# Six shared tiles instead of eight between attention and the routed experts

### Which function is being tuned?

```python
h = einsum('bhid,oi,od->bho', x, weighted_sum, weight)      # 4 x 512 tokens
h = concatenate([h, txt], axis=1)                           # 4 x 1024 tokens, 256 wide
h = h + attention(layernorm(h), w_qkv, w_proj, q_gain)      # 16 heads, 4 kv heads, causal
n = layernorm(h)
shared = gelu(n @ Wfc_s + bfc_s) @ Wproj_s + bproj_s        # every token, hidden 1024
p, i = top_k(softmax(n @ Wr), 2);  gate = p / sum(p)        # 2 of 8 experts
routed = sum over e of (gelu(n @ Wfc[e] + bfc[e]) @ Wproj[e] + bproj[e]) * gate[:, e]
out = h + shared + routed
```

### Which lines change?

FRONT goes from 8 to 6, so BACK goes from 8 to 10. The whole of `PLAN` is ordered anew; only its end is shown. `TAIL` is now 28 lines instead of 36, and routing of the last tokens (`c_slots.7`) stands one tile earlier in it. The last six chunks, which were asked for in two threes in tile 5, are asked for together at the start of tile 5, which is now the last front tile. The front rows are combined during the first back tiles alone, and nothing of them follows the last `finish`.

```diff
-FRONT = 8
+FRONT = 6
 BACK = FT - FRONT
...
 x_turn.1
--
 c_rms.7
-c_slots.6 c_rms_apply.7
--
--
--
--
+c_rms_apply.7
+-
+-
+c_scatter.6
 -
 c_turn.7.0
 c_project.7.0
 c_turn.7.1
-c_project.7.1 c_scatter.6 c_norm.7 c_norm_apply.7
+c_project.7.1
+c_norm.7 c_norm_apply.7
 -
 -
 c_turn2.7.0
--
-c_logits.7.0
-c_turn2.7.1
-c_logits.7.1 c_top2.7
--
+c_logits.7.0 c_turn2.7.1 c_logits.7.1 c_top2.7
 c_slots.7
--
--
 r_tiles.0
 -
 -
+-
+c_scatter.7
+-
+-
+-
 r_gates.0
-c_scatter.7
+-
 r_rows.0
...
         chunks_at = {(-1, 0): (0, 4), (0, 0): (4, 7), (0, 1): (7, 10), (1, 0): (10, 13), (1, 1): (13, 16), (2, 0): (16, 18),
-                     (2, 1): (18, 20), (4, 0): (20, 23), (4, 1): (23, 26), (5, 0): (26, 29), (5, 1): (29, 32)}
+                     (2, 1): (18, 20), (4, 0): (20, 23), (4, 1): (23, 26), (5, 0): (26, 32)}
...
-            sp.wait_ge(hx_step, 4 * (n + 1))
-            sp.dma_start(rows_of(out_rows, n), hx[:, n % 2]).then_inc(hx_out[n % 2], 16)
+            if n < FRONT:
+                sp.wait_ge(hx_step, 4 * (n + 1))
+                sp.dma_start(rows_of(out_rows, n), hx[:, n % 2]).then_inc(hx_out[n % 2], 16)
...
         for n in range(BACK):
-            if n >= 2:
+            if 2 <= n < FRONT:
                 pool.wait_ge(hx_step, 4 * (n - 1))
-            gather_rows(2 * n, n)
+            if n < FRONT:
+                gather_rows(2 * n, n)
...
-            if t > LASTS:
+            if LASTS < t <= LASTS + FRONT:
                 combine_front(t - LASTS - 1)
         finish(*half_index(TILES - 1), "back")
-        combine_front(FRONT - 1)
+        if FRONT == BACK:
+            combine_front(FRONT - 1)
```

More of the change, by code:

```diff
@@ L87 @@
 a_norm.0 a_norm_apply.0 a_turn.0.0 a_qkv.0.0 a_qkv.0.1 a_turn.0.1 a_qkv.0.2 a_qkv.0.3 a_squares.0 a_v.0 a_rotary.0 a_scale.0 a_pack_q.0 a_pack_k.0 a_q.0.0 a_q.0.1 a_q.0.2 a_q.0.3 a_k.0.0 a_k.0.1
-a_norm.1 a_norm_apply.1 m_mix.2.0
+a_norm.1 a_norm_apply.1
+w_load.0
 a_turn.1.0
-a_qkv.1.0 a_qkv.1.1 a_turn.1.1
-a_qkv.1.2 a_qkv.1.3 a_squares.1
-w_load.0 a_v.1 m_mix.2.1
--
-a_rotary.1
--
-a_scale.1 w_load.1 m_mix.2.2 a_pack_q.1
--
+a_qkv.1.0
+a_qkv.1.1 a_turn.1.1
+a_qkv.1.2 a_qkv.1.3
+a_squares.1 m_mix.2.0 a_v.1 a_rotary.1
@@ L98 @@
+m_mix.2.1
+m_mix.2.2
+a_scale.1 w_load.1
+a_pack_q.1
 a_pack_k.1
--
-a_q.1.0 a_q.1.1 w_split.0
-a_q.1.2 a_q.1.3
+w_split.0 a_q.1.0 a_q.1.1
+a_q.1.2 w_split.1 a_q.1.3 w_load.2
 a_k.1.0 a_k.1.1
-w_load.2
--
-c_rms.0
-m_mix.2.3 c_rms_apply.0 a_norm.2
--
-c_turn.0.0 a_norm_apply.2 a_norm.3
--
[L110 to L119, removed]
@@ L120 @@
-a_rotary.2 m_mix.4.0
--
[L122 to L128, removed]
--
[L130 to L133, removed]
--
--
-c_slots.0 w_split.5 a_pack_q.3
-c_rms.1
--
-w_split.6 m_mix.4.2 a_pack_k.3
-a_q.3.0 w_store.5 a_q.3.1 c_rms_apply.1
--
--
-c_scatter.0 c_turn.1.0 w_load.7
-c_project.1.0 w_split.7
@@ L230 @@
-a_k.6.1
--
[L232 to L236, removed]
--
[L238 to L246, removed]
--
-c_project.5.1 c_norm.5 w_load.31 w_split.30 w_load.32
--
+-
+-
+m_mix.2.3 c_rms.0
+c_rms_apply.0
+a_norm.2 c_turn.0.0
+a_norm_apply.2
@@ new lines @@
+w_split.2 w_load.3
+c_project.0.0 w_split.3 a_turn.2.0
+c_turn.0.1 a_qkv.2.0 a_norm.3 w_load.4
+c_project.0.1 c_norm.0 a_qkv.2.1
+c_norm_apply.0 w_split.4
+a_turn.2.1
+a_qkv.2.2 w_load.5
+a_norm_apply.3 a_qkv.2.3
+-
+a_squares.2
+-
+a_turn.3.0 c_turn2.0.0 a_v.2
+-
+a_rotary.2 a_scale.2
+a_pack_q.2 a_pack_k.2 w_store.4
+w_load.6
+a_qkv.3.0
+w_split.5 a_qkv.3.1
+a_turn.3.1 c_logits.0.0
+a_q.2.0 a_qkv.3.2 w_split.6
+a_q.2.1 c_turn2.0.1
+a_qkv.3.3 a_q.2.2
+a_squares.3 w_store.5 c_logits.0.1
+a_v.3 a_q.2.3
@@ new lines @@
+c_top2.0 a_k.2.0 w_load.7 a_rotary.3 a_k.2.1
+m_mix.4.0
+-
+w_load.8 c_slots.0 a_scale.3 w_split.7
+w_store.6 w_load.9
+m_mix.4.1
+a_pack_q.3 w_split.8
+a_pack_k.3 a_q.3.0 w_store.7 c_rms.1 m_mix.4.2
+c_rms_apply.1
+a_q.3.1
+a_q.3.2
+c_turn.1.0 w_split.9 w_store.8 a_q.3.3 w_load.10
+c_project.1.0
+c_turn.1.1 w_load.11 c_scatter.0 w_split.10
+w_store.9 c_project.1.1
+c_norm.1 a_k.3.0 a_k.3.1
+-
+c_norm_apply.1
+-
+c_turn2.1.0
+c_logits.1.0 c_rms.2
+m_mix.4.3 c_rms_apply.2 a_norm.4 w_load.12
+c_turn2.1.1 a_norm_apply.4 a_norm.5
@@ new lines @@
+w_store.10
+w_split.11
+c_logits.1.1 a_turn.4.0 c_turn.2.0
+a_qkv.4.0
+a_qkv.4.1 c_project.2.0 c_top2.1
+w_split.12 a_turn.4.1 c_slots.1
+w_store.11 a_qkv.4.2 c_scatter.1
+a_qkv.4.3 w_load.13 a_norm_apply.5
+a_squares.4 c_turn.2.1
+w_split.13
+a_v.4 a_turn.5.0 w_store.12 c_project.2.1
+c_norm.2 w_store.13
+m_mix.6.0 a_rotary.4
+-
+-
+a_scale.4 a_qkv.5.0 a_pack_q.4 w_load.14
+c_norm_apply.2 w_load.15 a_qkv.5.1
+a_pack_k.4 a_turn.5.1
+a_qkv.5.2 w_split.14
+a_qkv.5.3 c_turn2.2.0
+a_squares.5 a_q.4.0 a_v.5
@@ new lines @@
+w_store.14
+a_q.4.1 a_q.4.2
+a_q.4.3 w_load.16 c_logits.2.0 a_rotary.5
+a_k.4.0 w_split.15 a_scale.5 m_mix.6.1
+-
+a_k.4.1
+a_pack_q.5
+c_turn2.2.1 w_store.15 w_load.17
+a_pack_k.5 w_split.16
+a_q.5.0 c_rms.3 w_split.17
+a_q.5.1 c_logits.2.1 w_load.18 c_top2.2
+a_q.5.2 w_store.16 m_mix.6.2 c_rms_apply.3 w_load.19
+-
+c_slots.2 w_split.18 w_store.17
+c_turn.3.0
+a_q.5.3 a_k.5.0 w_store.18 w_split.19
+c_project.3.0
+c_scatter.2
+c_turn.3.1
+c_project.3.1 w_load.20 c_norm.3 a_k.5.1
+c_norm_apply.3
@@ new lines @@
+w_store.19
+-
+c_turn2.3.0
+-
+m_mix.6.3 c_logits.3.0 c_rms.4 c_rms_apply.4
+a_norm.6 w_load.21 c_turn2.3.1 a_norm_apply.6
+a_norm.7
+w_split.20
+w_split.21 a_turn.6.0
+w_load.22 w_load.23 c_logits.3.1 a_qkv.6.0
+c_top2.3 c_turn.4.0 a_qkv.6.1
+a_turn.6.1 w_store.20 a_norm_apply.7
+c_slots.3 a_qkv.6.2 a_qkv.6.3
+c_scatter.3 a_squares.6
+a_v.6
+w_store.21
+a_rotary.6 w_split.22
+a_turn.7.0 c_project.4.0
+a_qkv.7.0 w_load.24 c_turn.4.1 w_store.22 w_split.23
+a_qkv.7.1 c_project.4.1 w_load.25
+c_norm.4 a_scale.6 c_norm_apply.4 a_turn.7.1
@@ new lines @@
+w_store.23 a_qkv.7.2
+-
+a_pack_q.6 w_split.24 a_qkv.7.3
+w_store.24
+a_pack_k.6 a_q.6.0
+a_q.6.1 a_squares.7 c_turn2.4.0
+a_v.7
+a_q.6.2
+a_rotary.7 c_logits.4.0 w_load.26
+c_turn2.4.1
+-
+w_split.25 a_q.6.3 w_load.27
+a_k.6.0 a_scale.7 a_k.6.1
+a_pack_q.7 a_pack_k.7 c_logits.4.1 w_store.25
+w_split.26
+-
+w_load.28
+a_q.7.0 a_q.7.1 c_top2.4
+w_split.27 w_store.26
+a_q.7.2 c_rms.5 w_load.29
+-
+c_slots.4 c_rms_apply.5 a_q.7.3 w_store.27
+w_split.28 a_k.7.0 w_load.30
+w_store.28
+-
+a_k.7.1 c_turn.5.0 w_split.29
@@ L250 @@
+w_load.31 c_project.5.0
+c_turn.5.1
+c_scatter.4 w_store.29
+c_project.5.1 c_norm.5 w_split.30 w_load.32
 c_norm_apply.5
-c_rms.6
+-
 -
 c_turn2.5.0 w_split.31
-c_logits.5.0
--
[L256 to L262, removed]
--
[L264 to L274, removed]
@@ L275 @@
-w_store.34 w_store.35
-x_load.0 c_logits.6.1 c_top2.6 x_load.1
-x_turn.0
+w_store.30 c_logits.5.0
+c_rms.6
+c_turn2.5.1 w_store.31
+c_rms_apply.6 c_logits.5.1
+c_top2.5 w_load.33
+w_split.32
+c_slots.5
+c_scatter.5
+c_turn.6.0
+c_project.6.0 w_load.34 w_store.32
+c_turn.6.1 w_split.33
+c_project.6.1 c_norm.6
+w_store.33
+-
+w_load.35
+c_norm_apply.6
+w_split.34
+c_turn2.6.0 w_store.34 w_split.35
+w_store.35
+c_logits.6.0
+c_turn2.6.1
+x_load.0 c_logits.6.1
+-
+c_top2.6 x_turn.0
+c_slots.6
+x_load.1
@@ L304 @@
 -
-r_gates.0
+-
 c_scatter.7
-r_rows.0
 -
@@ L310 @@
 -
+r_gates.0
 -
--
--
--
+r_rows.0
 -
```

### What did one profiled run look like?

How to read it: one execution, slowest core, us unless ns; L and a number is a source line. 1 busy time by engine, 2 the same in 40 slices (tenths; PEclk the granted TensorE clock), 3 DMA queues, 4 the chain that set the end, 5 groups by cost and what they waited for, 6 DMA issues and landing times.

```text
span 1172.0 us, 28893 instructions
## 1 busy us (share of the span) xinstructions
PE 1088.5 (93%) x10194; PEld 774.7 (66%) x10195; DVE 732.2 (62%) x1513; ACT 604.8 (52%) x1034; POOL 223.7 (19%) x281
## 2 busy tenths in 40 slices
PE   6269999999997889999999999999999999999995
PEld 4135444544452334434899899899899899899894
DVE  5446686878786888754767544554554554554675
ACT  0136788677876888888555233233233223224441
POOL 1112121305212351430310000000000000001775
PEclk9579999999998999999999999999999999999998
DMA  8011131432334354455977111111111111112675
GB/s 293 18 37 55 37 104 60 145 130 92 122 118 154 109 179 146 153 171 185 342 234 271 47 54 45 45 54 45 49 50 45 54 45 45 54 46 91 192 217 158
DMA packets 77664, 131.46 MB, mean 112 GB/s; under 512 B 8464, under 2 KB 45584, under 8 KB 77456
## 3 DMA queue, kind: packets, MB, share of 16 engines
q1 hardware_dynamic: 71440, 113.58, 29.4%
q0 software_dynamic: 6144, 16.79, 4.5%
HBM read 78.17 MB, written 52.17 MB: 111 GB/s over the span
## 4 chain that ended last, share of the span: by engine, by line
PE 78%; POOL 7%; issue 5%; ACT 4%; DVE 4%; DMA 1%; POOLq 0%; DVEq 0%; SPq 0%; ACTq 0%
PE ps L1620 21%; PE ps L1639 21%; PE ps L1569 10%; PE ps L1555 7%; POOL wts L872 5%; PE ps L1474 5%; PE ps L1551 3%; ACT wts L944 3%; PE ps L1491 2%; PE ps L1486 2%; PE ps L1598 2%; PE ps L1497 1%; PE ps L1578 1%; PE ps L1512 1%; DMA xs_d<-wts,posi 1%
## 5 line engine op out<-in xcount | busy, mean ns | idle before, releaser
L963 ACT ACTIVATE work<-ps,bfc_t 128x256 f32<-128x256 f32 x408 | 171.1, 470 | 351.5 <-PE ps L1620 351.4
L944 ACT ACTIVATE wts<-ps 128x1024 f32<-128x1024 f32 (+3 forms) x384 | 292.2, 815 | 55.4 <-PE ps L1555 53.8
L1620 PE MATMUL ps<-work,wts 128*128 128x256 f16 x2640 | 297.5, 273 | 0.0
L1620 PEld LDWEIGHTS ps<-work,wts 128*128 (+1 forms) x2640 | 258.0, 98 | 29.8
L1639 PE MATMUL ps<-wts,work 128*128 (+1 forms) x2448 | 275.4, 273 | 0.0
L1639 PEld LDWEIGHTS ps<-wts,work 128*128 128x128 f16 x2448 | 237.5, 98 | 26.6
L1569 PE MATMUL ps<-wts 128*32 128x512 f32 (+3 forms) x1536 | 165.1, 502 | 0.0
L872 POOL DMA_INDIRECT wts<-ys_d,work x64 | 64.8, 1013 | 480.4 <-DMA ys_d<-stage 461.2
L1345 DVE TENSOR_TENSOR work<-work 128x512 f16<-128x512 f32 x204 | 138.9, 692 | 13.1 <-ACT work L974 7.7
L1327 DVE COPY work<-ps 128x1024 f16<-128x1024 f16 x55 | 38.0, 690 | 164.9 <-PE ps L1598 164.0
L1555 PE MATMUL ps<-wts 64*128 64x512 f16 (+3 forms) x768 | 122.6, 335 | 7.0 <-ACT wts L944 6.6
(11 more groups left out here) (163 smaller groups left out, 1019.3 us busy)
## 6 DMA issues: line engine op xcount, KB each, us to landing
wl_d<-split SPq DMA_DIRECT2D x32, 512.0 KB, 4.9
wts<-wl_d SPq DMA_DIRECT2D x32, 512.0 KB
work<-xs_d SPq DMA_DIRECT2D x39, 256.0 KB, 2.6
ys_d<-stage SPq DMA_DIRECT2D x39, 256.0 KB, 2.0
wts<-x SPq DMA_DIRECT2D x16, 512.0 KB, 4.3
stage<-L_ffn_Wfc SPq DMA_DIRECT2D x16, 512.0 KB, 4.5
stage<-L_ffn_Wproj SPq DMA_DIRECT2D x16, 512.0 KB, 4.9
fs_d<-wts SPq DMA_DIRECT2D x8, 512.0 KB, 3.0
```

Of the source, the lines that this page charges most:

```text
L944: act.activation(pbuf[:, u % 4, :, 0:w], ps[:, 2 * (u % 2):2 * (u % 2) + 2, 0:w], ACT.Exp, scale=HD ** -0.5).then_inc(e_done, 1)
L963: ins = act.activation(G[:, j, :], ps[:, v, a * TS:(a + 1) * TS], ACT.Gelu_apprx_tanh, bias=bfc_t[:, bass.ds(e * FJ + j, 1)], scale=1.0 / WS)
L1620: ins = pe.matmul(ps[:, v, a * TS:(a + 1) * TS], wts[:, bass.ds(w0 + (wpart * PART + o), P)], XT[:, s, 2 * xpart + c, :], start=n == 0, st ...
```

### What were the times without the change?

| what | before |
|---|---|
| time, median of 3 | 1173.08 us (1172.4 to 1173.58) |
| the profiled execution's own time | 1173.97 us |
| its span | 1172.0 us |
| PE busy | 1088.5 us (93%) |
| DVE busy | 732.2 us (62%) |
| ACT busy | 604.8 us (52%) |
| POOL busy | 223.7 us (19%) |
| mean granted TensorE clock | 0.974 |

### Did it help?

The kernel now needs 0.74% more time.

The changed kernel takes 1182.8 us (median of 4 runs, 1181.13 to 1183.26) against 1173.33 us for the kernel before (4 runs, 1172.4 to 1174.02): a ratio of 1.0074, with a 95% interval of 1.0061 to 1.0086. It is slower by about 9 us.

The account below looks back on a forecast made before the run. TensorE was taken to bound the kernel, so waits in the front add to the end. About 13.5 us idle plus 3.5 routing less 8.5 at the end gave near 9 us slower: 1182 us, range 1174 to 1190.

Parts of the forecast that it names:

- the idle stretch: Between the last down before the first routed up and that up: TensorE idle 11 to 16 us, about 13.5 in the sum.
- the routing: In the shorter front: later routing steps, packed into fewer quarters, cost 2 to 5 us more, 3.5 in the sum.
- the new order of attention's side work: In attention: the newly ordered side work may give or take 3 us.
- That the end gains 8 to 9 us: Behind TensorE's last matmul: about 6 us stay of 14.6, as nothing follows the last finish; saves 8 to 9 us.
- That TensorE waits for late weights at the first routed tile: At the first routed up: the last six chunks, issued behind the store of tile 4, leave TensorE idle 11 to 16 us.
- The issue after the end of that `down`: After the down just before the first routed up: 2 to 4 us until the last six weight chunks are issued.
- The 3 MB: Transfer of the last six weight chunks, before the first routed up: 9 to 12 us.

### Why was the prediction right or wrong?

The measured cause: with six front tiles TensorE reaches the first routed tile before the routed experts' weights are in. The last twelve of the 32 chunks (6.3 MB) have to wait for spare buffers, which are free near 601; SyncE, held until 605.5 by an earlier wait for scattered token rows, issues them from 608.3 on, and the last lands at 630.1. TensorE, which works in program order, has nothing to do from 614.0 until that `up`. With those twelve loads left out the kernel took 1162.4 us instead of 1182.8. These 20.4 us are, within a microsecond, the idle 17.4 and the 2.5 us at the lower clock behind it. With two more shared tiles in front, as before, the same loads are hidden.

The sum was forecast at 1182 us and measured at 1182.8, and that it came so close is luck. Against the middle of the forecast the idle stretch (17.4 us for 13.5), the routing (5.3 for 3.5) and the clock (2.5 for nothing) cost 8.2 us more; the new order of attention's side work, put at nothing either way, gained 8.4 us.

- **That the end gains 8 to 9 us: right.** Behind the last matmul 6.0 us are left of 14.6, a gain of 8.6 us. The last gather no longer ends the kernel.
- **That TensorE waits for late weights at the first routed tile: right in kind.** The step that failed is the account of it, that the last six chunks alone, issued behind the store of tile 4, hold it, for 11 to 16 us. It was 17.4 us, and leaving out those six gave back only 10.4 of the 20.4 us: six more, issued from 608.3 to 613.7, still held TensorE for 8.8 us. The limit is the passing of all twelve. The issue after the end of that `down` came 2.1 us later, as forecast (2 to 4). The 3 MB took 14.1 us from the first issue at 616.05 to the last landing at 630.1, more than the 9 to 12 forecast, since earlier chunks were still in the queue (the sixth of the twelve landed at 621.1); and 1.2 us passed between that landing and the first matmul, which the sum had not. The trace before could have told: it shows the first six of the twelve issued at 608.33 too, and the DMA engines still full at 617, where the first routed `up` of the changed kernel would stand without a wait (a row of the queue, and a window whose last columns are DMA share and GB/s):

```profile
608.33 4.47 SPq L704 DMA_DIRECT2D wts<-wl_d  x6
...
616.00:618.00 2.00, 2.00 (x21) 1.80 (x19) 1.83 (x7) 0.00 (x0) 1.39 (x3) 1.00 1.04 407
```

- **The cost of an idle TensorE: not forecast.** The clock fell to 0.50 during the wait, and the first `up` behind it took 2.5 us longer. The Trainium skill, page "TensorE: Matmul & The Clock Gate", section "Part 1: The HAM clock gate", says that an idle array falls back to 1.2 GHz and is released by activity; the trace agrees, with 0.50 granted from 620 to 636 and 1.00 again from 638.
- **Routing steps packed into fewer quarters, 2 to 5 us: mis-sized a little.** It was 5.3 us, from the first shared `up` to the end of the fifth `down` (70.1 us for 64.8). With the new order of attention's side work but eight front tiles, the same stretch took 64.4 us, so the cost belongs to the shorter front. TensorE waits 3.4 us in it, in five waits of at most 1.3 us, where it had none before. The rest is mostly a second, short fall of the clock: behind three of these waits 0.50 is granted from 586 to 588, and the second half of a `down` takes 4.45 us where its first half took 2.78:

```profile
579.78 2.78 PE L1634 MATMUL ps<-wts 128*128 128x256 f16 x24
...
585.12 4.45 PE L1634 MATMUL ps<-wts 128*128 128x256 f16 x24
```

- **The new order of attention's side work, 3 us either way: wrong in size.** It gained 8.4 us at the first shared `up`; with the new order alone and eight front tiles the kernel took 1165.9 us against 1173.8. The views of waits show one piece of it. In the kernel before, VectorE waited (total us, times, longest):

```profile
DVE work L1061 <- DMA xs_d<-wts,posi: 12.5, 3, 6.5
```

And TensorE there, in the same view and columns:

```profile
PE ps L1578 <- DVE wts L1242: 5.3, 1, 5.3
```

The normalization (`c_norm_apply`, `L1061`) had to wait for a scatter of token rows, and stood in VectorE's order ahead of the copy of attention sums (`L1242`) that TensorE needed. TensorE was held by it once, for 5.3 us. In the changed kernel VectorE waits for the scatter once, 2.0 us, and from 300 to 400 us TensorE is busy 96.8 us where it was 89.7. How much of the 8.4 us each moved step is worth was not tried.

So the shorter front by itself, its gain at the end counted in, costs about 17 us (1182.8 less 1165.9), and the new order, which came with it, pays for nearly half of that.

### What carries over to other kernels?

Tiles that run ahead of a stage are also the cover for that stage's loads: before taking two away, take the whole set of loads that can't start before a buffer is free, and set its bytes at the measured rate against the time that stays. Count from when the DMA engines become full, not from when the last transfer is issued. A wait in program order (here for scattered rows) also delays every transfer behind it, whatever it was meant for: with six loads put ahead of that wait, 7.5 us sooner, and the other six issued 4.2 us sooner, the kernel took 7.2 us less.

### What did the runs show of the hardware?

- The granted clock stayed at 1.00 when TensorE stopped at 614.0, was 0.86 from 618 to 620 and 0.50 from 620 on; after the restart at 631.32 it stayed at 0.50 to 636. In the run without the last six chunks, where TensorE stood still for 8.8 us from 614.4 on, 0.57 was granted from 616 to 620 and 0.50 from 620 to 624, and the first `up` took 6.9 us (623.35 to 630.25).
- While the last chunks were read from memory the transfers ran at 386 to 409 GB/s over 12 us (616 to 628). The Trainium skill, page "DMA: Bandwidth & Descriptors", section "Where 436 GB/s comes from", gives about 358 GB/s per core as the limit on the memory side and 435 on that of SBUF; the measured rate lies between them, above the first, so for this one core the lower limit did not hold.
- Between the landing of the last chunk and the first matmul that needed it lay 1.2 us (630.1 to 631.32). With the last six chunks left out it was 1.2 us as well (622.1 to 623.35), and with six chunks ahead of the wait for rows about 1.3 us (624.5 to 625.79). What fills it (the semaphore, or reading the tile's expert into a register behind that wait) stays open.
